# Attention with a group norm on one core: TensorE's side work in six of eight kinds of head put into other blocks

### Which function is being tuned?

```python
def _gn(v, G=32, eps=1e-5):
    g = v.reshape(B_, G, C_ // G, H_, W_)
    m = jnp.mean(g, axis=(2, 3, 4), keepdims=True)
    s = jnp.var(g, axis=(2, 3, 4), keepdims=True)
    return ((g - m) / jnp.sqrt(s + eps)).reshape(v.shape)

xs = jnp.reshape(_gn(x), (B, T, C))                # 16, 1024, 512
q = jnp.einsum('btc,hcd->bhtd', xs, Wq)            # k and v likewise, D = 64, 8 heads
scores = jnp.einsum('bhtd,bhsd->bhts', q, k) * D ** -0.5
att = jax.nn.softmax(scores, axis=-1)
out = jnp.einsum('bhts,bhsd->bhtd', att, v)        # heads side by side: 16, 1024, 512
out = out @ Wproj + bproj
return x + out.reshape(x.shape)
```

### What does the change do?

The amounts of side work stay as they are; their places in the blocks of `plain`, `values`, `norm`, `tokens`, `next` and `proj` change, `rows` and `end` stay. The blocks change in which VectorE takes token statistics (`STAT_SLOTS`, `MEAN_SLOTS`) and normalises (`NORM_SLOTS`), in which the denominators are fetched, inverted and applied (`DEN_SLOTS`, `INV_SLOTS`, `OUT_SLOTS`, `EARLY_*`), in which ScalarE casts the output (`CAST_SLOTS`), and in which it takes finished side work ahead of its exponentials (`LATE`). The load of the next batch's first four tiles moves from block 0 of head 2 to block 8. The text of the whole diff follows, as in the file.

```diff
--- before.py
+++ after.py
@@ -25,111 +25,111 @@
 
 WORK = {
     "plain": (
-        ((("qn", 0, 3),), ()),
-        ((), (("qn", 0, 2), ("mt", 1, 1))),
-        ((), (("row", 0, 2),)),
-        ((("qn", 0, 1),), (("qn", 0, 1), ("qn", 1, 1), ("row", 0, 2))),
-        ((("qn", 0, 2), ("row", 0, 1)), (("qn", 1, 1), ("row", 0, 2))),
-        ((), ()),
-        ((), (("row", 0, 2),)),
-        ((("qn", 0, 1),), (("qn", 1, 1),)),
-        ((("qn", 0, 1), ("row", 0, 1)), (("row", 0, 1),)),
+        ((("qn", 0, 5),), (("qn", 0, 1), ("mt", 1, 1))),
+        ((), (("row", 0, 1),)),
+        ((), (("qn", 0, 1), ("row", 0, 1), ("qn", 1, 1))),
+        ((), (("row", 0, 1),)),
+        ((), (("row", 0, 2), ("qn", 1, 2))),
+        ((("row", 0, 1),), (("qn", 0, 4), ("row", 0, 2))),
+        ((), (("row", 0, 1),)),
+        ((), (("row", 0, 2), ("qn", 1, 1))),
         ((), (("mt", 0, 1),)),
-        ((), (("row", 0, 1),)),
-        ((("row", 0, 1),), ()),
-        ((), ()),
-        ((("qn", 0, 1),), (("row", 0, 2),)),
-        ((("qn", 1, 9),), (("row", 0, 1),)),
+        ((("qn", 0, 1),), (("row", 0, 1),)),
+        ((), (("row", 0, 1),)),
+        ((), ()),
+        ((("row", 0, 1),), (("row", 0, 1),)),
+        ((), (("qn", 1, 8), ("row", 0, 1))),
+        ((), ()),
         ((), ()),
     ),
     "values": (
-        ((("v", 0, 13),), (("v", 0, 9),)),
-        ((("v", 0, 1),), (("v", 0, 1), ("row", 0, 2), ("v", 1, 1))),
-        ((), (("mt", 1, 1), ("v", 1, 4), ("row", 0, 1))),
-        ((("v", 1, 5),), (("row", 0, 2),)),
-        ((("v", 1, 3),), (("row", 0, 2), ("v", 1, 10))),
-        ((), (("qn", 0, 9), ("v", 1, 1))),
+        ((("v", 0, 17),), (("row", 0, 2), ("v", 1, 7))),
+        ((), (("v", 1, 1), ("mt", 1, 1))),
+        ((), (("v", 1, 8), ("row", 0, 2), ("v", 0, 6))),
+        ((("v", 0, 1), ("row", 0, 1)), (("v", 1, 2),)),
+        ((("v", 1, 2),), (("v", 1, 3),)),
+        ((("v", 1, 1), ("row", 0, 2)), (("qn", 0, 6),)),
+        ((), (("row", 0, 2), ("qn", 1, 3))),
+        ((), (("mt", 0, 1), ("qn", 0, 2))),
+        ((), (("qn", 1, 2), ("row", 0, 2))),
+        ((), ()),
+        ((("row", 0, 2),), ()),
+        ((("qn", 0, 4),), (("row", 0, 1),)),
         ((), (("row", 0, 2),)),
-        ((), (("qn", 0, 1),)),
-        ((("mt", 0, 1), ("row", 0, 1)), ()),
-        ((), (("row", 0, 2), ("qn", 1, 2))),
-        ((("qn", 1, 3),), (("qn", 0, 1), ("row", 0, 1))),
-        ((), (("qn", 0, 1), ("row", 0, 2), ("qn", 1, 1))),
-        ((), ()),
-        ((("row", 0, 1),), (("qn", 1, 6),)),
+        ((), (("qn", 1, 7),)),
         ((), ()),
         ((), ()),
     ),
     "norm": (
-        ((("qn", 0, 8),), (("row", 0, 2), ("qn", 0, 1))),
-        ((), (("mt", 1, 1),)),
-        ((), (("row", 0, 1),)),
+        ((("qn", 0, 6),), (("row", 0, 2),)),
+        ((), (("qn", 0, 1), ("mt", 1, 1))),
+        ((("row", 0, 2),), (("qn", 0, 1),)),
         ((), (("row", 0, 2),)),
-        ((), ()),
-        ((("row", 0, 2),), (("qn", 0, 1),)),
-        ((("row", 0, 2),), (("mean", 0, 1),)),
-        ((), (("qn", 0, 1), ("row", 0, 1), ("var", 0, 1), ("mt", 0, 1))),
+        ((), (("row", 0, 1),)),
+        ((("row", 0, 1),), ()),
+        ((), (("qn", 0, 2), ("mean", 0, 1))),
+        ((("row", 0, 1),), (("var", 0, 1),)),
+        ((("row", 0, 2),), (("qn", 0, 1), ("mt", 0, 1))),
+        ((), (("qn", 1, 1), ("qn", 0, 1))),
+        ((), (("row", 0, 2), ("qn", 1, 1))),
         ((), (("row", 0, 2),)),
-        ((), (("qn", 1, 4), ("qn", 0, 1))),
-        ((), (("row", 0, 1),)),
-        ((("row", 0, 1),), (("row", 0, 1),)),
         ((), (("qn", 1, 6),)),
-        ((), ()),
-        ((("qn", 1, 2),), (("row", 0, 1),)),
+        ((), (("row", 0, 1),)),
+        ((("qn", 1, 3),), (("qn", 1, 1),)),
         ((), ()),
     ),
     "tokens": (
+        ((("row", 0, 1),), (("row", 0, 1),)),
+        ((), (("xt", 0, 4), ("row", 0, 1))),
+        ((), (("row", 0, 2),)),
+        ((("xt", 1, 4), ("mt", 1, 1)), (("row", 0, 2), ("xt", 2, 4))),
+        ((), ()),
+        ((), (("row", 0, 2), ("xt", 3, 4))),
+        ((), ()),
+        ((), (("row", 0, 1),)),
         ((("row", 0, 1),), ()),
-        ((("mt", 1, 1),), (("xt", 0, 4),)),
+        ((), (("mt", 0, 1), ("mean", 1, 1))),
+        ((("row", 0, 1),), (("var", 1, 1),)),
         ((), (("row", 0, 2),)),
-        ((("xt", 1, 4),), (("row", 0, 2), ("xt", 2, 4))),
-        ((), (("row", 0, 2),)),
-        ((), (("xt", 3, 4), ("row", 0, 2))),
-        ((), ()),
-        ((), (("row", 0, 1),)),
-        ((), (("row", 0, 1),)),
-        ((), (("row", 0, 1), ("mt", 0, 1), ("mean", 1, 1))),
-        ((), (("row", 0, 1), ("var", 1, 1))),
-        ((), (("row", 0, 1),)),
-        ((), ()),
-        ((), (("row", 0, 2),)),
+        ((), ()),
+        ((("row", 0, 2),), ()),
         ((), (("xt", 4, 4),)),
         ((), ()),
     ),
     "next": (
-        ((("xt", 5, 4),), (("mt", 1, 1),)),
-        ((), (("xt", 6, 4),)),
-        ((), ()),
-        ((), (("xt", 7, 4), ("qk", 0, 12))),
-        ((), ()),
-        ((), (("qk", 1, 12), ("v", 0, 24))),
-        ((), (("row", 0, 2), ("v", 1, 15))),
-        ((), (("v", 1, 9), ("row", 0, 1))),
-        ((("v", 2, 9),), (("v", 2, 6), ("row", 0, 1))),
-        ((("v", 2, 3), ("row", 0, 2), ("v", 3, 7)), (("row", 0, 2), ("v", 3, 5), ("v", 2, 6))),
-        ((("v", 3, 1), ("mt", 0, 1)), (("row", 0, 1), ("v", 3, 7))),
-        ((("row", 0, 1),), (("v", 3, 3),)),
-        ((("v", 3, 1),), (("row", 0, 2),)),
-        ((("qn", 0, 2),), (("qn", 0, 10), ("qn", 1, 10), ("row", 0, 2))),
-        ((), (("qn", 1, 2), ("row", 0, 2))),
+        ((("xt", 5, 4),), ()),
+        ((("mt", 1, 1),), (("xt", 6, 4),)),
+        ((), (("xt", 7, 4),)),
+        ((), (("qk", 0, 12),)),
+        ((("v", 0, 22),), ()),
+        ((), (("v", 0, 2), ("row", 0, 2))),
+        ((), (("row", 0, 1), ("qk", 1, 12), ("v", 1, 14))),
+        ((), (("v", 1, 10), ("row", 0, 1))),
+        ((("v", 2, 4), ("row", 0, 2)), (("v", 2, 5), ("v", 3, 10))),
+        ((("row", 0, 2), ("v", 2, 2)), (("row", 0, 1), ("v", 2, 13), ("v", 3, 11))),
+        ((("row", 0, 1), ("v", 3, 3)), (("qn", 0, 1), ("row", 0, 2))),
+        ((), (("mt", 0, 1), ("qn", 0, 4))),
+        ((("qn", 0, 2),), (("qn", 0, 5), ("row", 0, 2), ("qn", 1, 3))),
+        ((), (("qn", 1, 9), ("row", 0, 1))),
+        ((), (("row", 0, 1),)),
         ((), ()),
     ),
     "proj": (
-        ((), ()),
-        ((), (("row", 0, 1), ("mt", 1, 1))),
-        ((), ()),
-        ((("row", 0, 2),), (("row", 0, 3), ("proj", 0, 12))),
-        ((), (("proj", 1, 12), ("row", 0, 2))),
-        ((), (("row", 0, 1), ("proj", 2, 12))),
-        ((), (("row", 0, 1), ("proj", 3, 12))),
-        ((), (("proj", 4, 12),)),
-        ((("mt", 0, 1),), ()),
-        ((("proj", 5, 12),), (("row", 0, 2),)),
-        ((), ()),
-        ((("proj", 6, 12),), ()),
-        ((("row", 0, 2),), (("proj", 7, 12),)),
-        ((), (("qn", 0, 12),)),
-        ((), (("qn", 1, 12), ("row", 0, 2))),
+        ((), (("row", 0, 1),)),
+        ((), (("row", 0, 2),)),
+        ((), (("mt", 1, 1),)),
+        ((("row", 0, 1),), (("row", 0, 1),)),
+        ((("row", 0, 1),), (("proj", 0, 12), ("row", 0, 2))),
+        ((), (("row", 0, 2), ("proj", 1, 12))),
+        ((), (("proj", 2, 12), ("row", 0, 1))),
+        ((), (("row", 0, 1),)),
+        ((("proj", 3, 12),), ()),
+        ((("row", 0, 1),), (("proj", 4, 12),)),
+        ((), (("proj", 5, 12),)),
+        ((), (("proj", 6, 12), ("mt", 0, 1))),
+        ((), (("proj", 7, 12),)),
+        ((), (("qn", 0, 12), ("qn", 1, 12), ("row", 0, 2))),
+        ((), (("row", 0, 1),)),
         ((), ()),
     ),
     "rows": (
@@ -172,28 +172,28 @@
 
 TAKE_QN = 13
 
-STAT_SLOTS = ((2, 2, 4, 6), (6, 7, 7, 7))
-
-MEAN_SLOTS = (6, 9)
-
-NORM_SLOTS = ((10, 11, 13, 15), (12, 13, 14, 15))
-
-DEN_SLOTS = (10, 0)
-
-INV_SLOTS = (11, 3)
+STAT_SLOTS = ((0, 3, 3, 4), (7, 7, 8, 8))
+
+MEAN_SLOTS = (5, 8)
+
+NORM_SLOTS = ((12, 12, 14, 14), (12, 12, 13, 15))
+
+DEN_SLOTS = (7, 0)
+
+INV_SLOTS = (9, 1)
 
 ROWS_SLOTS = (12, 4)
 
-OUT_SLOTS = (14, 5)
-
-EARLY_ROWS, EARLY_OUT = (12, 3), (14, 4)
+OUT_SLOTS = (13, 5)
+
+EARLY_ROWS, EARLY_OUT = (12, 4), (13, 5)
 
 
 PROJ_SLOTS = tuple(slot for slot, sides in enumerate(WORK["proj"]) for kind, a, n in sides[0] + sides[1] if kind == "proj" and n == 12)
-CAST_SLOTS = (0, 1, 2, 3, 4, 6, 7, 9)
+CAST_SLOTS = (0, 2, 3, 4, 5, 6, 8, 9)
 SPLIT_SLOTS = tuple(slot + 1 for slot in CAST_SLOTS)
 
-LATE = {"plain": (1, 2, 3, 4, 5, 6, 8, 10, 13, 14), "tokens": (1, 2, 4, 6, 7, 9, 11), "next": (0, 2, 4, 6, 8, 9, 10, 11, 13, 14), "proj": (3, 6, 7, 9, 10, 11, 13, 14), "values": (1, 2, 3, 5, 6, 8, 9, 13), "norm": (1, 2, 4, 8, 9, 10, 12, 13)}
+LATE = {"plain": (2, 3, 5, 8, 9, 10, 12, 14), "tokens": (2, 4, 5, 6, 7, 8, 9, 11, 12, 13), "next": (0, 1, 2, 4, 6, 7, 8, 10, 11, 13, 14), "proj": (1, 4, 5, 6, 8, 9, 10, 14), "values": (1, 2, 4, 6, 7, 8, 10, 11, 12, 14), "norm": (1, 2, 5, 6, 7, 8, 9, 10, 11, 14)}
 
 
```

(2 more changed lines are left out.)

### What does the profiler show before the change?

The page is one execution under the profiler, slowest core; times in us unless marked ns, Lnnn a source line. Parts: engine busy times, 40 slices in busy tenths (PEclk is TensorE's granted clock), DMA queues, the critical chain, the costliest instruction groups (busy, mean ns, idle before and its releaser), DMA issues.

```text
span 4507.1 us, 61751 instructions
## 1 busy us (share of the span) xinstructions
PE 4443.3 (99%) x20864; PEld 3611.5 (80%) x20864; DVE 2650.1 (59%) x5031; ACT 2952.2 (66%) x5640; POOL 2843.6 (63%) x2223
## 2 busy tenths in 40 slices
PE   8999999999999999999999999999999999999998
PEld 6878788787887878878888788878888788887886
DVE  6665646556465565655656566465664656647454
ACT  5766757667576675766757567575675757657575
POOL 4666666666566665665666656666666666566566
PEclk9999999999999999999999999999999999999999
DMA  2111111111111111121121211212112111121101
GB/s 75 39 47 53 36 55 38 52 48 39 55 35 57 44 38 58 34 60 42 35 68 27 62 41 33 69 30 61 38 33 67 38 56 35 35 65 38 58 23 57
DMA packets 156825, 211.42 MB, mean 47 GB/s; under 512 B 56544, under 2 KB 57568, under 8 KB 156512
## 3 DMA queue, kind: packets, MB, share of 16 engines
q1 hardware_dynamic: 156512, 207.47, 16.4%
HBM read 105.12 MB, written 34.08 MB: 31 GB/s over the span
## 4 chain that ended last, share of the span: by engine, by line
PE 89%; DVE 6%; ACT 2%; DMA 1%; issue 1%; POOL 1%; SPq 0%; DVEq 0%; POOLq 0%; ACTq 0%
PE bank L654 15%; PE bank L706 10%; PE bank L866 9%; PE bank L700 9%; PE bank L699 9%; PE bank L868 9%; PE bank L867 9%; PE bank L666 8%; PE bank L684 8%; DVE prob_l L1019 1%; DVE smax L1081 1%; PE bank L672 1%; ACT prob_h L884 1%; DVE xs L1048 1%; DVE k_hl L1062 1%
## 5 line engine op out<-in xcount | busy, mean ns | idle before, releaser
L1257 POOL TENSOR_TENSOR prob_l<-prob,prob_h 128x512 fp32r<-128x512 f32 x1660 | 2141.0, 1296 | 1568.4 <-ACT prob_h L884 1550.8
L1081 DVE TENSOR_REDUCE smax<-bank 128x1 f32<-128x512 f32 x2048 | 1347.6, 683 | 714.0 <-PE bank L706 706.7
L884 ACT ACTIVATE prob<-bank 128x512 f32<-128x512 f32 x2048 | 1234.4, 603 | 741.9 <-PE bank L700 606.6
L884 ACT ACTIVATE prob_h<-bank 128x512 fp32r<-128x512 f32 x2048 | 1229.3, 600 | 399.6 <-PE bank L868 349.5
L866 PE MATMUL bank<-prob_h,vh 128*128 128x512 f32 x2048 | 820.6, 401 | 6.7 <-ACT acc L994 5.2
L699 PE MATMUL bank<-q_hh,k_hl 128*128 128x512 f32 x2048 | 825.0, 403 | 0.1
L700 PE MATMUL bank<-q_lm,k_h 65*128 65x512 f32 x2048 | 809.8, 395 | 0.0
L867 PE MATMUL bank<-prob_h,vl 128*128 128x512 f32 x2048 | 807.3, 394 | 0.0
L868 PE MATMUL bank<-prob_l,vh 128*128 128x512 f32 x2048 | 806.9, 394 | 0.0
L706 PE MATMUL bank<-k_hl,q_hh 128*128 128x512 f32 x2048 | 711.3, 400 | 20.0 <-DVE smax L1081 9.5
L1019 DVE TENSOR_TENSOR prob_l<-prob,prob_h 128x512 fp32r<-128x512 f32 x388 | 318.3, 820 | 379.7 <-ACT prob_h L884 377.5
(11 more groups left out here) (76 smaller groups left out, 5089.9 us busy)
## 6 DMA issues: line engine op xcount, KB each, us to landing
xs<-in_x SPq DMA_DIRECT2D x252, 256.0 KB, 2.9
q_hh<-q_hh SPq DMA_DIRECT2D x256, 128.0 KB, 2.2
k_hl<-k_h SPq DMA_DIRECT2D x256, 128.0 KB, 2.3
inv_b<-inv_dram SPq DMA_DIRECT2D x256, 128.0 KB, 2.8
out_x<-xs SPq DMA_DIRECT2D x128, 256.0 KB, 2.0
q_lm<-q_lm SPq DMA_DIRECT2D x256, 2.0 KB
den<-acc SPq DMA_DIRECT2D x256, 2.0 KB, 1.8
inv_dram<-inv SPq DMA_DIRECT2D x256, 2.0 KB, 1.3
```

Source lines behind the costliest of these rows:

```text
L884: return nc.scalar.activation(out, ps[ST + bank][:, :], ACT.Exp, scale=SCALE)
L1081: nc.vector.tensor_reduce(smax[:, 2 * t + half:2 * t + half + 1], ps[SM + turn][:, :], AX.X, ALU.max).then_inc(rows_used, 1)
L1257: nc.gpsimd.tensor_tensor(prob_l[:, r3, :], prob[:, ring2, :], prob_h[:, r3, :].bitcast(F32), ALU.subtract).then_inc(prob_l_pool, 1)
```

### How long did it take before?

| | |
|---|---|
| median of 3 runs | 4508.2 us (4507.4 to 4512.03) |
| the profiled execution's own time | 4508.89 us |
| its span | 4507.1 us |
| granted TensorE clock, mean | 0.999 |
| PE busy (matmuls) | 4443.3 us, 99% |
| PEld busy (weight loads) | 3611.5 us, 80% |
| DVE busy (VectorE) | 2650.1 us, 59% |
| ACT busy (ScalarE) | 2952.2 us, 66% |
| POOL busy (GpSimd) | 2843.6 us, 63% |

### What happened to the run time?

Run time stayed within half a per cent, down by 0.33%.

The kernel after takes 4493.48 us (median of 6 runs, 4491.26 to 4495.06) beside 4509.25 us before on the same chip: a ratio of 0.9967, 95% interval 0.9957 to 0.9977, 15.8 us less.

What follows compares the result with a forecast made beforehand. The prediction took TensorE, with matmuls busy 99% of the span, to bound the kernel, so only gaps in its stream could change. Its terms summed as 4508 - 8 - 8 - 10 + 8 = 4490 us, range 4455 to 4520.

Steps and rivals of the forecast that it cites:

- The variance matmul waits 8 us less, as VectorE reaches the spread sooner: In norm and tokens: VectorE reaches the spread one or two 0.68 us reductions sooner, about 8 us of 24 less.
- The q_lm wait shrinks by 8 us, as normalising ends one block earlier: Wait for transposed maxima, 16 times: VectorE's normalising in norm ends one block earlier, about 8 of 13.8 us less.
- Rows one at a time take a third, 10 us, off the smax wait: Wait for row maxima still in a score bank, 29.4 us: rows more often come singly, 10 us less.
- The acc wait stays: The 26.7 us wait for the sum's copy stays: proj's first block still has nothing ahead of the sum.
- Row 4 in next and the reciprocal one block into a head cost 8 us: In next, row 4 follows the second key half by 5.2 us; VectorE awaits denominators one block in; 8 us for both.
- The blocked reciprocal: VectorE, blocked early by denominators, returns score banks late: TensorE loses 0.3 us in 128 heads, 38 us; slower: chance 0.15.

### Why the total was right and its steps were not

Predicted were 4490 us, between 4455 and 4520; measured were 4493.48, 15.8 us less than before. The direction and the sum held. That the sum came so near is in good part luck: of the terms one was wrong in sign, others in cause or in size, and their errors offset each other.

**The main cause.** The side work of the plain head carries the outcome: put alone into the kernel before, with its late takes, it gives 4495.26 us against 4508.01, ratio 0.9971 (0.9960 to 0.9982), 12.8 us of the whole change's 15.8. Before, the `mt` of the second half stood in block 1 and two rows right behind it in block 2; the second row needs the bank that the `mt` holds until VectorE has copied it to `q_lm`, and TensorE stood 0.8 us there in every batch. Now the `mt` is in block 0 and the rows come one at a time in blocks 1 to 3. That is worth 0.54 us a batch in the first plain head. Another 0.27 us a batch goes in the tokens head, where VectorE has the copies of the second `qn` behind it sooner, as this projection ends one block earlier in the plain head. The parts of this edit weren't run apart; that these are its two paths is read from the traces. The rest of the change is worth little in sum: per batch the proj head gains 0.90 us, and norm, next and the tokens head take it back (norm 0.39 us, next 0.13, tokens 0.29 above the kernel before and 0.56 above what the plain head's part alone gave it). The whole change without the plain head's part wasn't run.

**"The variance matmul waits 8 us less, as VectorE reaches the spread sooner": failed, in sign.** It waited 23.8 us before and 32.0 us after. Counted from the mean matmul, VectorE did come to the multiplication ahead of the spread sooner, by 0.34 us in norm and 0.21 in tokens, and then stood in the spread: the addition of a 128x4 tile took 1148 ns in the median instead of 164. In 23 of the 30 cases in the heads it began just behind the start of a GpSimd instruction of 1.29 us and ended with it. With its first operand, the squared deviation, written to and read from PSUM and nothing else changed, it took 161 ns every time, and the kernel 4471.01 us, 22 us less than the change; the norm head then takes 28.50 us and tokens 26.24, both less than before the change (28.65 and 27.07). Before, the instruction ahead of it, `dev` times `dev`, had met the same hold and took 0.73 us in the median; the change mostly moved which of the two met GpSimd. What the prediction had missed is that VectorE's time for a tiny instruction was taken as its own, when it depends on what GpSimd does beside it. The Trainium skill ("SBUF — State Buffer", Who interferes with whom) says that a VectorE instruction with two SBUF inputs contends with a GpSimd instruction that reads SBUF, and one with at most one SBUF input outside the two-port modes doesn't; by that rule one input in PSUM is enough, and the traces agree, 1148 against 161 ns. The prediction also left out the other side of the wait: in norm the change takes a side matmul of 0.23 us out of the stretch between mean and variance, and from the one to the other took 2.00 us before and 2.04 after, so there the wait grew mostly by what TensorE no longer had to do.

**"The q_lm wait shrinks by 8 us, as normalising ends one block earlier": too small, and the larger cause was another.** The wait fell from 13.8 to 0.9 us. But with normalising moved alone it rose to 15.5 us and the kernel took 4512.25 us against 4508.67, no gain; with the plain head's side work moved alone it fell to 5.9 us, though VectorE made the copy no sooner (5.44 us into the head in both). There it was the longer way on TensorE between the `mt` and the row that needs its bank. The other 5.0 us came with the rest of the change, where the copy starts 4.04 us into the head: the two normalising instructions ahead of it in that head take 1.14 us together instead of 1.38 and 0.87. Whether the normalising blocks or the earlier denominators did that isn't shown; normalising may count once the other things are in place.

**"Rows one at a time take a third, 10 us, off the smax wait": the size near, the cause right in part.** At the rows it fell by 21.1 us (29.4 to 8.3), and 9.1 us of that came back at the `mt`, which now waits 10.2 us for `smax` (1.1 before). Net 12 us. Of the 21.1, 6.9 us came with the plain head's part alone and lay in block 2 of the tokens head, whose rows that run left in place: there VectorE was free sooner, and no row was spread.

But a shorter wait isn't yet time. The largest part of the smax wait was in block 3 of the proj head, 1.19 us a batch, with 0.47 us under "issue" beside it, before five rows were through. With those rows spread and nothing else, the wait for `smax` fell by 12.5 us and the kernel took 4512.11 us against 4508.67, nothing gained: the first projection, right behind, waited for GpSimd's `o_l` instead. With the projections a block later as well it took 4509.59 us against 4508.01, and the third projection waited, since GpSimd's bias addition was late. The change did shorten that head, by 0.90 us; with its placement put back, 0.54 us of it went and 0.36 us stayed. The likeliest source of what stayed is the earlier reciprocal: before, VectorE stood 0.74 us for the denominators right ahead of the five maxima of block 3, and with the reciprocal two blocks ahead it starts them 5.43 us into the head instead of 5.85. That wasn't tried by itself.

**"The acc wait stays": failed mildly.** It fell from 26.7 to 19.4 us; 3.2 us of the 7.3 came with the plain head's part alone.

**"Row 4 in next and the reciprocal one block into a head cost 8 us": wrong in place.** Neither shows as a break. The next head is 0.13 us longer, 2 us in all, and there TensorE waits at the `mt`, which was moved up to the start of block 1. The blocked reciprocal, the strongest way to a slower kernel (4520 us), didn't come about: VectorE stands for the denominators as long as before (44.9 us in all, 45.1 before), and the row matmuls wait 8.3 us for `smax` where they waited 29.4. In the proj head the earlier reciprocal seems to have helped. No run moved the denominators alone.

**Not foreseen:** the transposes of `xt` in block 14 of tokens now wait under "issue", 10.6 us in 16 times. One of those places in the kernel after:

```profile
2213.87 1.28 POOL L1282 TENSOR_TENSOR o<-acc,inv_b 64x512 f32<-64x512 f32 x1
2213.93 1.96 DVE L1048 TENSOR_SCALAR xs<-xs,gmean,rstd 128x512 f32<-128x512 f32 x2
...
2215.55 0.42 PEld L672 LDWEIGHTS bank<-ident,xs 128*128 128x128 f32 x4 [0.64 <-issue]
```

Two instructions that take 0.55 and 0.54 us there in the kernel before together take 1.96 us, beside a GpSimd multiplication that was in block 14 and is now in block 13. It looks like the same kind of hold, but no run isolates it, and the normalising blocks of this head moved as well.

### What carries over to other kernels?

When one engine is 99% busy and work is only moved, add up its breaks by place, and ask of each what would wait right behind it: a wait that stands in front of another is worth nothing until both are gone. Where an engine's queue has no gap up to the result that is waited for, try more distance between producer and consumer on the waiting engine before reordering the queue: here the distance gained 12.8 us together with an earlier projection, and the one other order that was tried gained nothing. Work taken out of a stretch in which the bounding engine waits uncovers the wait. And look at VectorE's small SBUF instructions beside GpSimd's long ones before moving blocks: one operand in PSUM, put on top of the new table, was worth 22 us, more than the table itself (16 us). It wasn't tried in the kernel before, where that addition took 164 ns and the instruction ahead of it was held.

### What did the runs show of the hardware?

A VectorE addition of a 128x4 tile with both operands in SBUF took 161 to 165 ns when no GpSimd `tensor_tensor` on 512 columns had begun ahead of it. When it began behind the start of one of 1.29 us, in 23 of 32 cases of the kernel after, it took 1.13 to 1.20 us and ended 0.02 to 0.03 us after it. It wasn't held by one that began 0.04 us behind it: the multiplication at 2117.79, GpSimd's at 2117.83, took 0.16 us. With one operand in PSUM the addition took 161 ns in all 32 cases, also within such an instruction, while the multiplication ahead of it, with both inputs in SBUF and its output in PSUM, still took up to 1249 ns. VectorE's `tensor_scalar` on a 128x512 SBUF tile took 0.53 us at least and up to 2.64 us in the kernel after; all 47 of 128 that took over 0.7 us ran beside a GpSimd instruction.
